# Attention scores as plain float32 matmuls on two 64-row tiles, instead of split float32r matmuls on the full array

### What does this kernel compute?

```python
x = L0_attn_x                                   # (8, 1024, 256)
n = _layernorm(x, axis=-1)
q = jnp.einsum('bsd,hpd->bhsp', n, q_w) + q_b   # 16 heads of 64
k = jnp.einsum('bsd,hpd->bhsp', n, k_w) + k_b
v = jnp.einsum('bsd,hpd->bhsp', n, v_w) + v_b
scores = jnp.einsum('bhqp,bhkp->bhqk', q, k) / jnp.sqrt(jnp.float32(64))
attn = jax.nn.softmax(scores, axis=2)
ctx = jnp.einsum('bhqk,bhkp->bqhp', attn, v)
x = x + _layernorm(ctx.reshape(8, 1024, 1024) @ l_w.T + l_b)
n = _layernorm(x, axis=-1)
n_prev = shifted by one token
r = sigmoid((mu_r * n + (1 - mu_r) * n_prev) @ W_r.T)
f = relu((mu_k * n + (1 - mu_k) * n_prev) @ W_k.T) ** 2
out = x + _layernorm(r * (f @ W_v.T))
```

### What does the change do?

q and k stay in plain float32, one ScalarE instruction for each part of 512 tokens. Row half r of the array holds a head's 64 features, and its two query halves are computed at once by two matmuls, one on each 64-row half of the array, into the two banks of the score tile. A copy `kx_t` of k with the heads' rows exchanged is made by DMA, so each head's keys stand on both row halves. For the second half of the queries the q projection itself comes out with the heads exchanged, by a second copy of 64 weight columns in `w_raw` (320 columns instead of 256) and a third row of biases. The low parts (`split_qk`) on GpSimd, the second and third ScalarE instruction, and `move_q` are gone. The diff is cut to its core:

```diff
@@ -36,6 +36,9 @@
+    W_COLS = 2 * P + Dh
+    W_Q = (slice(0, P), slice(Dh, Dh + P))
+    W_K = slice(Dh + P, W_COLS)
@@ -57,12 +60,9 @@
-        q_st = sb("q_st", [P, 2, 2, S], F32R)
-        k_st = sb("k_st", [P, 2, 2, S], F32R)
-        k_sw = sb("k_sw", [P, 2, 2, S], F32R)
+        q_t = sb("q_t", [P, 2, 2, HALF])
+        k_t, kx_t = sb("k_t", [P, 2, S]), sb("kx_t", [P, 2, S])
         e_ring = sb("e_ring", [P, 4, S])
-        qk_f = sb("qk_f", [P, 2, HALF])
-        q_lo = sb("q_lo", [P, S], F32R)
@@ -182,15 +182,10 @@
         QK = (("k", 0), ("q", 0), ("q", 1), ("k", 1))
+        BIAS_ROW = (1, 0, 2, 1)
@@ -297,7 +294,9 @@
             def load_w(n, pair):
                 sp.wait_ge(w_lo_done, n + 1)
                 sp.sem_inc(sp_passed, 1)
-                sp.dma_start(w_raw[:, :, :], wqk[pair]).then_inc(w_raw_dma, 16)
+                sp.dma_start(w_raw[:, :, 0:P], wqk[pair][:, :, 0:P]).then_inc(w_raw_dma, 16)
+                sp.dma_start(w_raw[:, :, P:P + Dh], wqk[pair][:, :, 0:Dh]).then_inc(w_raw_dma, 16)
+                sp.dma_start(w_raw[:, :, W_K], wqk[pair][:, :, P:2 * P]).then_inc(w_raw_dma, 16)
 
             def store_v(i, b, t):
                 sp.wait_ge(in_step, in_at(i, "v1"))
@@ -310,22 +309,11 @@
                 sp.sem_inc(sp_passed, 1)
-            def move_q(n, par):
-                sp.wait_ge(lo_first, n * 4 + 3)
+            def move_k(n, par, c):
+                sp.wait_ge(f_done, f_at(n, QK.index(("k", c))))
                 sp.sem_inc(sp_passed, 1)
-                sp.dma_start(q_st[Dh:P, par, 0, :].bitcast(F32), q_lo[0:Dh, :].bitcast(F32)).then_inc(q_dma, 16)
-                sp.wait_ge(lo_done, lo_at(n, 2))
-                sp.sem_inc(sp_passed, 1)
-                sp.dma_start(q_st[0:Dh, par, 1, :].bitcast(F32), q_lo[Dh:P, :].bitcast(F32)).then_inc(q_dma, 16)
-
-            def move_k(n, par, c):
-                sp.wait_ge(lo_done, lo_at(n, QK.index(("k", c))))
-                sp.sem_inc(sp_passed, 1)
-                for dst, src in ((k_st, k_sw), (k_sw, k_st)):
-                    sp.dma_start(dst[Dh:P, par, 0, halves(c)].bitcast(F32),
-                                 src[0:Dh, par, 0, halves(c)].bitcast(F32)).then_inc(k_dma[c], 16)
-                    sp.dma_start(dst[0:Dh, par, 1, halves(c)].bitcast(F32),
-                                 src[Dh:P, par, 1, halves(c)].bitcast(F32)).then_inc(k_dma[c], 16)
+                sp.dma_start(kx_t[Dh:P, par, halves(c)], k_t[0:Dh, par, halves(c)]).then_inc(k_dma[c], 16)
+                sp.dma_start(kx_t[0:Dh, par, halves(c)], k_t[Dh:P, par, halves(c)]).then_inc(k_dma[c], 16)
 
             def load_context(n, stored):
                 sp.wait_ge(c_lo_done, n + 1)
@@ -427,25 +412,6 @@
-            def split_qk(n, par, u):
-                pool.wait_ge(hi_done, hi_at(n, u))
-                pool.sem_inc(pool_passed, 1)
-                kind, c = QK[u]
-                if u == 1:
-                    pool.wait_ge(q_dma, n * 32 + 32)
-                    pool.sem_inc(pool_passed, 1)
-                for h, done in enumerate((lo_first, lo_done)):
-                    rows = head_rows(h)
-                    if kind == "q":
-                        low(q_lo[rows, halves(c)], qk_f[rows, u % 2, :],
-                            q_st[rows, par, h, halves(c)]).then_inc(done, 1)
-                    else:
-                        low(k_sw[rows, par, h, halves(c)], qk_f[rows, u % 2, :],
-                            k_st[rows, par, h, halves(c)]).then_inc(done, 1)
-
-                    pool.wait_ge(done, n * 4 + (u + 1) if h == 0 else lo_at(n, u))
-                    pool.sem_inc(pool_passed, 1)
-
@@ -568,21 +529,13 @@
                     last = act.activation(dst[:, buf, :, bass.ts(t, P)], src[:, :, :].bitcast(F32), ACT.Copy)
                 last.then_inc(xt_done, 1)
 
-            def full_qk(n, pair, u):
+            def keep_qk(n, par, pair, u):
+                kind, c = QK[u]
                 act.wait_ge(qk_done, qk_at(n, u))
-                act.wait_ge(lo_done, lo_at(n, u - 2))
                 act.sem_inc(act_passed, 1)
-                act.activation(qk_f[:, u % 2, :], side[1][:, :], ACT.Identity,
-                               bias=qk_bias[:, "qk".index(QK[u][0]), bass.ds(pair, 1)],
-                               scale=Dh ** -0.5 if QK[u][0] == "q" else 1.0).then_inc(f_done, 1)
-
-            def high_qk(n, par, u):
-                kind, c = QK[u]
-                act.wait_ge(f_done, f_at(n, u))
-                for h in range(2):
-                    last = act.activation((q_st if kind == "q" else k_st)[head_rows(h), par, h, halves(c)],
-                                          qk_f[head_rows(h), u % 2, :], ACT.Copy)
-                last.then_inc(hi_done, 1)
+                act.activation(q_t[:, par, c, :] if kind == "q" else k_t[:, par, halves(c)], side[1][:, :],
+                               ACT.Identity, bias=qk_bias[:, BIAS_ROW[u], bass.ds(pair, 1)],
+                               scale=Dh ** -0.5 if kind == "q" else 1.0).then_inc(f_done, 1)
 
@@ -960,7 +910,7 @@
                 kind, half = QK[u]
-                w = slice(0, P) if kind == "q" else slice(P, 2 * P)
+                w = W_Q[half] if kind == "q" else W_K
                 buf = (n // 8) % 2
                 split_product(side[1][:, :],
                               [(w_hi[:, k, w], w_lo[:, k, w], xt_hi[:, buf, k, halves(half)],
@@ -968,16 +918,17 @@
 
             def scores(i, par, kt):
                 if kt == 0:
-                    pe.wait_ge(q_dma, i * 32 + 64)
-                    pe.wait_ge(k_dma[0], i * 64 + 64)
+                    pe.wait_ge(f_done, f_at(i, 2))
+                    pe.wait_ge(k_dma[0], i * 32 + 32)
                 if kt == KT // 2:
-                    pe.wait_ge(k_dma[1], i * 64 + 64)
+                    pe.wait_ge(k_dma[1], i * 32 + 32)
+                keys = bass.ts(kt, P)
                 for h in range(2):
                     pe.wait_ge(exp_done, i * 16 + (kt * 2 + h + 1))
-                    for c in range(2):
-                        for k in (k_st, k_sw):
-                            mm = pe.matmul(score[h][:, halves(c)], k[:, par, h, bass.ts(kt, P)],
-                                           q_st[:, par, h, halves(c)], start=k is k_st, stop=k is k_sw)
+                    for r in range(2):
+                        c = r ^ h
+                        mm = pe.matmul(score[h][:, halves(c)], (k_t if r == h else kx_t)[head_rows(r), par, keys],
+                                       q_t[head_rows(r), par, c, :], start=True, stop=True)
                     mm.then_inc(scores_done, 1)
 
             def weighted(i, kt):
```

More of the change, by code:

```diff
@@ L72, in attention_ffn_block @@
         c_hi, c_lo = sb("c_hi", [P, PAIRS, P], F32R), sb("c_lo", [P, PAIRS, P], F32R)
-        w_raw = sb("w_raw", [P, DC, 2 * P])
-        w_hi, w_lo = sb("w_hi", [P, DC, 2 * P], F32R), sb("w_lo", [P, DC, 2 * P], F32R)
+        w_raw = sb("w_raw", [P, DC, W_COLS])
+        w_hi, w_lo = sb("w_hi", [P, DC, W_COLS], F32R), sb("w_lo", [P, DC, W_COLS], F32R)
         x_n = sb("x_n", [P, D])
@@ L87, in attention_ffn_block @@
         ident = sb("ident", [P, P])
-        qk_bias = sb("qk_bias", [P, 2, PAIRS + 1])
+        qk_bias = sb("qk_bias", [P, 3, PAIRS + 1])
         mu_sb = sb("mu_sb", [P, 2, DC])
@@ L124, in attention_ffn_block @@
             "max_done inv_done in_step c_hi_done post_step mix_step tail_step")
[L126 to L130, removed]
+        exp_done, f_done, w_hi_done, xt_done, y_step, ff_step, c_out_done = sems(
+            "exp_done f_done w_hi_done xt_done y_step ff_step c_out_done")
+        v_scaled_done, w_lo_done, c_lo_done, ka_lo_done, mix_lo_done = sems(
+            "v_scaled_done w_lo_done c_lo_done ka_lo_done mix_lo_done")
         rstd_in, rstd_att, rstd_x1, rstd_ff = sems("rstd_in rstd_att rstd_x1 rstd_ff")
-        x_in_dma, w_raw_dma, x_res_dma, c_in_dma, v_pair_dma, v_out_dma, q_dma = sems(
-            "x_in_dma w_raw_dma x_res_dma c_in_dma v_pair_dma v_out_dma q_dma")
+        x_in_dma, w_raw_dma, x_res_dma, c_in_dma, v_pair_dma, v_out_dma = sems(
+            "x_in_dma w_raw_dma x_res_dma c_in_dma v_pair_dma v_out_dma")
         k_dma = sems("k_dma0 k_dma1")
@@ L149, in attention_ffn_block @@
             "act": ((exp_done, 2), (xt_done, 1), (c_out_done, 1)),
-            "pool": ((v_scaled_done, 8), (lo_done, 2), (w_lo_done, 1), (c_lo_done, 1), (ka_lo_done, 1)),
-            "sp": ((v_out_dma, 16), (q_dma, 32), (c_out_dma, 16), (out_dma, 16)),
+            "pool": ((v_scaled_done, 8), (w_lo_done, 1), (c_lo_done, 1), (ka_lo_done, 1)),
+            "sp": ((v_out_dma, 16), (c_out_dma, 16), (out_dma, 16)),
         }
@@ L287, in _ @@
             sp.dma_start(v_bias[:, :], vb.partition_broadcast(P)).then_inc(bias_dma, 16)
-            sp.dma_start(qk_bias[:, :, :], bqk).then_inc(bias_dma, 16)
+            sp.dma_start(qk_bias[:, 0:2, :], bqk).then_inc(bias_dma, 16)
```

(29 more changed lines are left out.)

### What does the profiler show before the change?

How to read it: one execution, slowest core, us unless ns; L and a number is a source line. 1 busy time by engine, 2 the same in 40 slices (tenths; PEclk the granted TensorE clock), 3 DMA queues, 4 the chain that set the end, 5 groups by cost and what they waited for, 6 DMA issues and landing times.

```text
span 3045.6 us, 54491 instructions
## 1 busy us (share of the span) xinstructions
PE 2964.4 (97%) x13824; PEld 1813.2 (60%) x13824; DVE 2249.3 (74%) x3444; ACT 1923.3 (63%) x3397; POOL 1397.6 (46%) x1790
## 2 busy tenths in 40 slices
PE   7999999999999999999999999999999999999966
PEld 5555555666666666666666666666666666555555
DVE  5555567777777777777777777777777777777767
ACT  3666666666666666666666666666666666666631
POOL 2333344454454444444444444444444444454434
PEclk9999999999999999999999999999999999999987
DMA  5333333333333333333333333333333333323211
GB/s 159 85 88 86 93 99 94 99 93 93 100 93 93 98 93 92 99 93 91 100 93 90 101 93 89 101 94 88 95 102 87 103 94 85 89 77 90 80 59 41
DMA packets 240583, 281.09 MB, mean 92 GB/s; under 512 B 18704, under 2 KB 174480, under 8 KB 240272
## 3 DMA queue, kind: packets, MB, share of 16 engines
q1 hardware_dynamic: 164752, 238.50, 27.8%
q10 hardware_dynamic: 75776, 41.95, 4.6%
HBM read 104.21 MB, written 75.50 MB: 59 GB/s over the span
## 4 chain that ended last, share of the span: by engine, by line
PE 89%; DVE 4%; issue 2%; DMA 2%; POOL 2%; ACT 1%; SPq 0%; POOLq 0%; DVEq 0%; ACTq 0%
PE side L940 30%; PE context L989 29%; PE score L979 29%; DVE neg_max L756 1%; DMA q_st<-q_lo 1%; POOL q_lo L411 1%; PE context L940 1%; DVE mix L790 1%; DVE mix L795 1%; PE side L1008 0%; PE side L947 0%; DMA v_scr<-c_out 0%; DVE gate L811 0%; ACT qk_f L575 0%; DVE stats L719 0%
## 5 line engine op out<-in xcount | busy, mean ns | idle before, releaser
L591 ACT ACTIVATE e_ring<-score,neg_max 128x1024 f32<-128x1024 f32 x1024 | 1132.8, 1111 | 640.2 <-DVE neg_max L756 610.6
L756 DVE TENSOR_REDUCE neg_max<-score 128x1 f32<-128x1024 f32 x1024 | 1205.2, 1219 | 311.0 <-PE score L979 304.9
L989 PE MATMUL context<-e_ring,v_scaled 128*64 128x512 f32 x4096 | 991.8, 605 | 4.7 <-POOL v_scaled L455 4.2
L979 PE MATMUL score<-q_st,k_st 128*128 128x512 f32 x2048 | 820.5, 401 | 11.1 <-DMA q_st<-q_lo 5.7
L979 PE MATMUL score<-q_st,k_sw 128*128 128x512 f32 x2048 | 802.9, 392 | 0.0
L455 POOL TENSOR_TENSOR v_scaled<-v_pair,e_inv 128x128 f32<-128x128 f32 x512 | 205.4, 401 | 932.9 <-DVE e_inv L761 855.1
L989 PEld LDWEIGHTS context<-e_ring,v_scaled 128*64 128x64 f32 x4096 | 248.3, 136 | 479.5 <-issue 453.8
L411 POOL TENSOR_TENSOR q_lo<-qk_f,q_st 64x512 fp32r<-64x512 f32 x256 | 327.8, 1281 | 353.9 <-ACT q_st L583 331.1
L979 PEld LDWEIGHTS score<-q_st,k_st 128*128 128x128 f32 x2048 | 385.7, 188 | 108.7 <-ACT e_ring L591 33.8
L979 PEld LDWEIGHTS score<-q_st,k_sw 128*128 128x128 f32 x2048 | 386.2, 189 | 68.3
L411 POOL TENSOR_TENSOR k_sw<-qk_f,k_st 64x512 fp32r<-64x512 f32 x256 | 326.5, 1275 | 115.1 <-ACT k_st L583 91.0
(11 more groups left out here) (149 smaller groups left out, 3848.7 us busy)
## 6 DMA issues: line engine op xcount, KB each, us to landing
k_st<-k_sw SPq DMA_DIRECT2D x256, 128.0 KB, 2.3
k_sw<-k_st SPq DMA_DIRECT2D x256, 128.0 KB, 2.4
q_st<-q_lo SPq DMA_DIRECT2D x128, 256.0 KB, 2.8
v_pair<-v_scr SPq DMA_DIRECT2D x64, 512.0 KB, 3.8
c_scr<-c_out ACTq DMA_DIRECT2D x64, 512.0 KB, 3.2
c_in<-c_scr SPq DMA_DIRECT2D x64, 512.0 KB, 3.6
v_scr<-v_out SPq DMA_DIRECT2D x60, 512.0 KB, 3.2
w_raw<-in_wqk SPq DMA_DIRECT2D x64, 256.0 KB, 2.7
```

The lines of the kernel that those rows point to most:

```text
L591: act.activation(e_ring[:, (2 * kt + h) % 4, :], score[h][:, :], ACT.Exp, bias=neg_max[:, kt % 2, h:h + 1], accum_out=e_sum[:, kt % 2, h:h ...
L756: dve.reduce_max(neg_max[:, kt % 2, h:h + 1], score[h][:, :], AX.X, negate=True).then_inc(max_done, 1)
L979: mm = pe.matmul(score[h][:, halves(c)], k[:, par, h, bass.ts(kt, P)], q_st[:, par, h, halves(c)], start=k is k_st, stop=k is k_sw)
L989: mm = pe.matmul(context[head_rows(h), halves(c)], v_scaled[:, kt % 2, head_rows(h)], e_ring[:, (2 * kt + h) % 4, halves(c)], start=kt == ...
```

### How fast was the old version?

| what | value |
|---|---|
| median of 3 runs | 3043.95 us (3043.5 to 3047.2) |
| span of the profiled execution | 3045.6 us |
| TensorE matmul busy | 2964.4 us (97%), 13824 matmul records |
| TensorE weight loads | 1813.2 us (60%) |
| VectorE busy | 2249.3 us (74%) |
| ScalarE busy | 1923.3 us (63%) |
| GpSimd busy | 1397.6 us (46%) |
| DMA | 281.09 MB, mean 92 GB/s |
| chain that ended last | PE 89%; DVE 4%; issue 2%; DMA 2%; POOL 2%; ACT 1% |
| scores (L979) | 4096 matmul records, 820.5 + 802.9 us busy |
| context (L989) | 4096 matmul records, 991.8 us busy |

### Faster or slower?

New time over old: 1.0061, so slower.

The changed kernel takes 3063.8 us, median of 4 runs (3061.24 to 3066.4), against 3043.72 us for the kernel before on the same chip: a ratio of 1.0061, 95% interval 1.0047 to 1.0075. That is 20 us or 0.6% slower, within the stated range and 4 us from the predicted 3060 us.

A forecast was written before the change was run, and what follows sets the result against it. TensorE alone was taken to bound the steady part: 0.045 us more per score group, times 512, is +23 us, less 7 us of first-slot waits, giving 3060 us; range 2990 to 3125 us.

The forecast's parts named there:

- What bounds the kernel: From the prologue's end until the last slots TensorE alone bounds; work taken from ScalarE, GpSimd and DMA queues buys nothing there.
- the waits of the first slots: TensorE's waits in the first slots go, 5.7 us for the move of q and little else; 7 us less in all.
- Row halves run two at a time: Score matmuls on row halves pair as the context's column halves do; if not, small chance, over 3800 us.
- The size of the score group: Each of 512 score groups takes 1.98 to 2.08 us, likeliest 2.01, against 1.965 before: 0.045 us more, +23 us.
- entering another shape: At the start of each score group, entry into another tile shape adds 0.09 to 0.19 us to 1.87 us.
- weights twice as wide: In each new score group, wider weights add an estimated 0.02 us.
- The other side: Third tile-shape change per step is free: score group falls some 0.15 us, kernel about 2965 us; faster by over 0.2%: 0.33.

### Why was the prediction right?

**The main cause.** The kernel became 20 us slower (3063.8 against 3043.7 us) because TensorE, which is busy for all of the steady part, pays for a third change of tile shape in 486 of its 512 steps, and this outweighs the faster streaming of the new scores. In such a step the array went from the full shape to column halves and back; now it goes from the full shape to row halves (scores), to column halves (context) and back. With the context matmuls put on row halves too, which takes this one change away and leaves the number of matmuls as it is, the kernel took 2993.2 us, 71 us less. The same edit in the kernel before, where it takes no change away, cost 12 us.

**What bounds the kernel: right in the main.** The prediction said that only TensorE counts, and that the work taken from GpSimd and ScalarE buys only the waits of the first slots, 7 us. With the shorter path for q and k alone, and the scores left as full-array float32r matmuls, the kernel took 3036.6 us against 3046.3 us: 10 us, with an interval from 5 to 12 us, for some 630 us less on GpSimd and 320 us less on ScalarE. Of the 13 us between the two profiled executions (3045.6 and 3032.6 us), some 6 lie in the first eight slots, 2 before the first context matmul and 4 in the 48 slots after, which the prediction had put at nothing.

**Row halves run two at a time: right.** The prediction inferred it from the context matmuls, which ran two at a time on column halves. The trace after shows both halves starting within 0.01 us, with a pair of records every 0.43 us. The Trainium skill, TensorEngine Tiling (Array Packing), section Tiling Modes, says that tiles work independently, so that loads and matmuls of different tiles go in parallel; the trace agrees.

**The size of the score group: right in its total, 2.01 us predicted and 2.01 measured, not in each term.** The prediction took the 1.87 us of the context group, which runs on column halves, added some 0.12 us for entering another shape and, as an estimate, 0.02 us for weights twice as wide. No run shows the 0.02: pairs follow at 0.43 us with 64 columns of weights on column halves as with 128 columns on row halves. Entering row halves cost 0.20 us, 0.10 before the first pair and 0.10 on it, against the 0.12 us that was added and the 0.05 us that the 1.87 us already held. The two misses are small and cancel, which is luck.

The trace splits the change into gain and loss. The streaming got cheaper: four pairs of records at 0.43 us are 1.72 us, where eight float32r matmuls, 0.231 us from start to start, were 1.85 us. But entering row halves costs 0.20 us, and leaving them for column halves 0.09 us, where the old group had only the step of 0.09 us into column halves. So 0.13 us of gain meets 0.20 us more of changes. By slots the loss is 0.05 us a step (45.73 to 46.15 us for eight steps); the rest comes back in the `side` work, for a reason that was not looked into. With the new score matmuls alone in the kernel before, the loss was 25 us; the prediction had 23.

The Trainium skill, TensorEngine Tiling (Array Packing), section Tiling Modes, says that changing the tiling mode, other than changing the tile within a mode, drains TensorE. The trace agrees in that a change of mode costs time and a change of tile within a mode does not: within row halves the pairs follow at 0.43 us, at a change the step is 0.52 or 0.53 us. A drain itself is not seen in it.

**The other side: not borne out.** The prediction named as the strongest way to a faster kernel that a third change might be free, which would give about 2965 us. It isn't free. Taking it away, with the context matmuls on row halves too, gave 2993 us: 71 us or 0.14 us a step, of which 0.10 lie on the last score pair and 0.05 on the first context pair. The 12 us that the same edit cost in the kernel before are not to be added to this: there the context is entered from the full shape, and the first pair then takes 0.53 us on row halves and 0.48 on column halves, while the pairs after it follow at 0.43 us on either.

**Left open.** The two halves of the change, the score matmuls alone (+25 us) and the shorter path of q and k alone (-10 us), add to +15 us, and the whole measured +20, with an interval of 14 to 23 us; whether the missing 5 us are real was not tried.

### What carries over to other kernels?

When one engine is busy all through the steady part, price a change in the gaps between that engine's starts: busy totals of the other engines say little. On TensorE, count the changes of tile shape in a step and give neighbouring groups the same shape; here a change between two half shapes cost 0.14 us beside groups of 1.9 us, which turned a cheaper way to stream the scores into a slower kernel. An edit that tests such a cost needs its control in the other kernel, since it may do something else as well.

### What was not expected of the hardware?

Plain float32 on two row halves streams a little faster than its float32r split on the full array: 1.72 us for the four pairs of a step against 1.85 us for eight matmuls that give the same products. A full-array float32r matmul of 512 columns stands 0.23 us before the next; a pair of float32 records stands 0.43 us before the next and does the work of two of them.

Not every change of shape costs the same. From the full shape into row halves it was 0.20 us, into column halves 0.14 us (0.09 before the first pair, 0.05 on it), and from row to column halves 0.14 to 0.15 us.

The order of work mattered far more than the shapes. Putting the context matmuls between the scores of the two heads, with no work added, took 3600 us in both kernels, 540 us more than the kernel after: VectorE's 1.2 us maximum and ScalarE's 1.1 us exponential then sit between head 1's late scores and the next context group.
